# Expert weights fetched in fewer, larger requests, with two input chunks joined into one of 4 MB

## The edit

The w1/w0 chunks 1 and 2 are stored side by side and fetched as one (4 MB in bf16); the w2 chunks are fetched in two pairs (2 MB each), both with one buffer, so w2's chunk 0 loses its second one. The moments of the requests and the blocks in which they are live move: the joined input chunks are fetched after chunk 2 of an expert's third block (or its last), chunk 3 after that of the second block (before: chunk 3 in the first, 2 in the second, 1 in the third). In the head, the statistics of tiles 4 to 7 are taken in two pairs, and two of the first weight requests wait for a later point of the attention.

```diff
-        if t == 2:
-            o += [("LS", i) for i in range(4, 8)] + [("NW", 4, 4)]
+        if t in (2, 4):
+            o += [("LS", t + 2), ("LS", t + 3), ("NW", t + 2, 2)]
...
-    wad = [[wex[:, (36 * q + 8 * i) * KB:(36 * q + 8 * i + 8) * KB] for i in range(3)] for q in range(2)]
-    wbd = [wex[:, (36 * q + 24) * KB:(36 * q + 28) * KB] for q in range(2)]
+    wad12 = [wex[:, 36 * q * KB:(36 * q + 16) * KB] for q in range(2)]
+    wad3 = [wex[:, (36 * q + 16) * KB:(36 * q + 24) * KB] for q in range(2)]
     sa0 = wex[:, 28 * KB:36 * KB]
-    sbn = [None] + [sb(f"sb{n}", [128, 4 * KB], BF16, (128 + 8 * (n - 1)) * KB) for n in (1, 2, 3)]
+    sbp = [sb(f"sb{n}", [128, 8 * KB], BF16, (120 + 16 * n) * KB) for n in range(2)]
...
         def y_step(s):
             b, nn = divmod(s, 4)
-            t.wait_ge(d_b[nn], 16 + (32 if nn == 0 else 16) * b)
+            if nn % 2 == 0:
+                t.wait_ge(d_b[nn // 2], 16 + 16 * b)
...
-                t.wait_ge(d_a[nn], 16 + (16 if nn == 0 else 32) * b)
+                if nn == 0:
+                    t.wait_ge(d_a0, 16 + 16 * b)
+                elif nn == 1:
+                    t.wait_ge(d_a12, 16 + 32 * b)
+                elif nn == 3:
+                    t.wait_ge(d_a3, 16 + 32 * b)
...
-                for i in range(3):
-                    v.tensor_scalar(out=an, in0=lc, scalar1=float(i), scalar2=None, op0=ALU.is_equal)
-                    if i:
-                        v.scalar_tensor_tensor(out=tmp, in0=lc, scalar=float(i), in1=last, op0=ALU.is_lt, op1=ALU.mult)
+                for i in range(2):
+                    v.tensor_scalar(out=an, in0=lc, scalar1=float(i + 1), scalar2=None, op0=ALU.is_equal)
+                    v.scalar_tensor_tensor(out=tmp, in0=lc, scalar=float(i + 1), in1=last, op0=ALU.is_lt, op1=ALU.mult)
...
-        for n in (1, 2, 3):
-            g.dma_start(out=wad[0][n - 1], in_=wa_in[n][0:128, :]).then_inc(d_a[n], 16)
-            if n == 1:
-                g.dma_start(out=wbd[0], in_=wb_in[0][0:128, :]).then_inc(d_b[0], 16)
+        g.wait_ge(s_av, 45)
+        g.dma_start(out=wad12[0], in_=wa12_in[0:128, :]).then_inc(d_a12, 16)
+        g.wait_ge(s_av, 55)
+        g.dma_start(out=wad3[0], in_=wa3_in[0:128, :]).then_inc(d_a3, 16)
         g.wait_ge(s_g, len(GEV))
-        for n in (1, 2, 3):
-            g.dma_start(out=sbn[n][:], in_=wb_in[n][0:128, :]).then_inc(d_b[n], 16)
+        for n in range(2):
+            g.dma_start(out=sbp[n][:], in_=wb_in[n][0:128, :]).then_inc(d_b[n], 16)
...
             if b + 1 < NB:
                 g.wait_ge(s_h0, 4 * b + 1)
-                rows(sa0, wa_in[0], idx_s, b, d_a[0])
+                rows(sa0, wa0_in, idx_s, b, d_a0)
             if b:
                 g.wait_ge(s_y, 4 * b - 2)
-                rows(sbn[1][:], wb_in[1], idx_s, b - 1, d_b[1])
-            if b + 1 < NB:
-                g.wait_ge(s_h0, 4 * b + 2)
-                for q in range(2):
-                    rows(wad[q][0], wa_in[1], idx_d[2][q], b, d_a[1])
-            if b:
-                g.wait_ge(s_y, 4 * b - 1)
-                rows(sbn[2][:], wb_in[2], idx_s, b - 1, d_b[2])
+                rows(sbp[0][:], wb_in[0], idx_s, b - 1, d_b[0])
...
             if b + 1 < NB:
                 g.wait_ge(s_h0, 4 * b + 3)
                 for q in range(2):
-                    rows(wad[q][1], wa_in[2], idx_d[1][q], b, d_a[2])
+                    rows(wad12[q], wa12_in, idx_d[1][q], b, d_a12)
             if b:
                 g.wait_ge(s_y, 4 * b)
-                rows(sbn[3][:], wb_in[3], idx_s, b - 1, d_b[3])
+                rows(sbp[1][:], wb_in[1], idx_s, b - 1, d_b[1])
                 scatter(b - 1)
             if b + 1 < NB:
                 g.wait_ge(s_h0, 4 * b + 4)
                 for q in range(2):
-                    rows(wad[q][2], wa_in[3], idx_d[0][q], b, d_a[3])
-                g.wait_ge(s_y, 4 * b + 1)
-                for q in range(2):
-                    rows(wbd[q], wb_in[0], idx_d[2][q], b, d_b[0])
+                    rows(wad3[q], wa3_in, idx_d[0][q], b, d_a3)
```

More of the change, by code:

```diff
@@ L129, in build_program @@
     wp_in = nc.dram_tensor("wp", [128, 8192], F32, kind="ExternalInput")
-    wa_in = [nc.dram_tensor(f"wa{n}", [NE * 128, 8192], F32, kind="ExternalInput") for n in range(4)]
-    wb_in = [nc.dram_tensor(f"wb{n}", [NE * 128, 4096], F32, kind="ExternalInput") for n in range(4)]
+    wa0_in = nc.dram_tensor("wa0", [NE * 128, 8192], F32, kind="ExternalInput")
+    wa12_in = nc.dram_tensor("wa12", [NE * 128, 16384], F32, kind="ExternalInput")
+    wa3_in = nc.dram_tensor("wa3", [NE * 128, 8192], F32, kind="ExternalInput")
+    wb_in = [nc.dram_tensor(f"wb{n}", [NE * 128, 8192], F32, kind="ExternalInput") for n in range(2)]
     b2p_in = nc.dram_tensor("b2p", [9, D], F32, kind="ExternalInput")
@@ L169, in build_program @@
     idx_s = perm("idx_s", [128, NB], I32)
-    idx_d = [[perm(f"idx_d{i}{q}", [128, NB], I32) for q in range(2)] for i in range(3)]
+    idx_d = [[perm(f"idx_d{i}{q}", [128, NB], I32) for q in range(2)] for i in range(2)]
     tok_g = perm("tok_g", [128, NB], I32)
@@ L239, in build_program @@
     D0A, D1A = base, base + 72 * KB
-    wex = sb("wex", [128, 64 * KB], BF16, 0)
-    wad = [[wex[:, (36 * q + 8 * i) * KB:(36 * q + 8 * i + 8) * KB] for i in range(3)] for q in range(2)]
-    wbd = [wex[:, (36 * q + 24) * KB:(36 * q + 28) * KB] for q in range(2)]
+    wex = sb("wex", [128, 60 * KB], BF16, 0)
+    wad12 = [wex[:, 36 * q * KB:(36 * q + 16) * KB] for q in range(2)]
+    wad3 = [wex[:, (36 * q + 16) * KB:(36 * q + 24) * KB] for q in range(2)]
     sa0 = wex[:, 28 * KB:36 * KB]
-    sbn = [None] + [sb(f"sb{n}", [128, 4 * KB], BF16, (128 + 8 * (n - 1)) * KB) for n in (1, 2, 3)]
+    sbp = [sb(f"sb{n}", [128, 8 * KB], BF16, (120 + 16 * n) * KB) for n in range(2)]
     bt = sb("bt", [128, 1024], F32, OTH + 6 * KB)
@@ L285, in build_program @@
     d_wp = sem("d_wp")
-    d_a = [sem(f"d_a{n}") for n in range(4)]
-    d_b = [sem(f"d_b{n}") for n in range(4)]
+    d_a0 = sem("d_a0")
+    d_a12 = sem("d_a12")
+    d_a3 = sem("d_a3")
+    d_b = [sem(f"d_b{n}") for n in range(2)]
     d_xr = [sem(f"d_xr{i}") for i in range(3)]
@@ L506, in dyn @@
             t.reg_add(r, rp, off)
-            v = bass.RuntimeValue.of_register_unchecked(r, min_val=base, max_val=base + 128 * KB - 1024,
+            v = bass.RuntimeValue.of_register_unchecked(r, min_val=base, max_val=base + 120 * KB - 1024,
                                                         guaranteed_mod_val=0, out_of_modulus=2)
@@ L518, in y_step @@
                 for h in range(2):
[L519 to L523, removed]
+                    o = (nn % 2) * 4096 + j * 1024 + h * 512
+                    rhs = sbp[nn // 2][:, o:o + 512]
                     m = t.matmul(psav[h][:], acT[s % 2][:, j * 128:(j + 1) * 128], rhs,
@@ L817, in dve_program @@
             elif n == "RT3" and it[1] == 5:
-                for i in range(3):
-                    v.tensor_scalar(out=an, in0=lc, scalar1=float(i), scalar2=None, op0=ALU.is_equal)
-                    if i:
-                        v.scalar_tensor_tensor(out=tmp, in0=lc, scalar=float(i), in1=last, op0=ALU.is_lt, op1=ALU.mult)
-                        v.drain()
-                        v.tensor_tensor(an, an, tmp, ALU.add)
+                for i in range(2):
+                    v.tensor_scalar(out=an, in0=lc, scalar1=float(i + 1), scalar2=None, op0=ALU.is_equal)
+                    v.scalar_tensor_tensor(out=tmp, in0=lc, scalar=float(i + 1), in1=last, op0=ALU.is_lt, op1=ALU.mult)
+                    v.drain()
+                    v.tensor_tensor(an, an, tmp, ALU.add)
                     v.drain()
@@ L939, in act_program @@
                 ti = it[1]
-                s.wait_ge(s_st, 2 if ti < 2 else 4 if ti < 4 else ti // 4 * 4 + 4)
+                s.wait_ge(s_st, ti // 2 * 2 + 2 if ti < 8 else ti // 4 * 4 + 4)
                 if ti >= 10:
@@ L1124, in pool_program @@
             gather(b)
-        g.dma_start(out=sa0, in_=wa_in[0][0:128, :]).then_inc(d_a[0], 16)
-        for n in (1, 2, 3):
-            g.dma_start(out=wad[0][n - 1], in_=wa_in[n][0:128, :]).then_inc(d_a[n], 16)
-            if n == 1:
-                g.dma_start(out=wbd[0], in_=wb_in[0][0:128, :]).then_inc(d_b[0], 16)
+        g.dma_start(out=sa0, in_=wa0_in[0:128, :]).then_inc(d_a0, 16)
+        g.wait_ge(s_av, 45)
+        g.dma_start(out=wad12[0], in_=wa12_in[0:128, :]).then_inc(d_a12, 16)
+        g.wait_ge(s_av, 55)
+        g.dma_start(out=wad3[0], in_=wa3_in[0:128, :]).then_inc(d_a3, 16)
         g.wait_ge(s_g, len(GEV))
-        for n in (1, 2, 3):
-            g.dma_start(out=sbn[n][:], in_=wb_in[n][0:128, :]).then_inc(d_b[n], 16)
+        for n in range(2):
+            g.dma_start(out=sbp[n][:], in_=wb_in[n][0:128, :]).then_inc(d_b[n], 16)
         g.wait_ge(s_ao, 64)
@@ L1215, in host_layout @@
     w2 = f(L0_ffn_w2).transpose(0, 2, 1).reshape(NE, 4, 4, 128, 1024)
```

(4 more changed lines are left out.)

## What the kernel has to compute

```python
xn = _layernorm(x, axis=-1)
# windowed attention, 16 heads, windows of 256 queries and 512 keys, then the projection
# mixture of experts on the same xn: E, TOP_K, D, H = (8, 2, 1024, 2048)
logits = xt @ gate_w.T + gate_b
top_v, top_i = jax.lax.top_k(logits, TOP_K)
h0 = jnp.einsum('td,ehd->eth', xt, w0) + b0[:, None, :]
h1 = jnp.einsum('td,ehd->eth', xt, w1) + b1[:, None, :]
act = h0 * jax.nn.silu(h1)
out_all = jnp.einsum('eth,edh->etd', act, w2) + b2[:, None, :]
# the two chosen experts' outputs, weighted by softmax(top_v), are summed
x = x + attention(xn) + experts(xn)
```

## The kernel as it stood

| what | value |
|---|---|
| median of 3 runs | 1520.66 us (1509.66 to 1538.1) |
| the profiled execution | 1504.19 us, span of the slowest core 1502.6 us |
| PE busy in the span | 1284.2 us (85%) |
| software DMA queue, share of 16 engines | 55.2%, 139.98 MB |
| DMA packets | 88107, of them under 512 B 61271 |
| chain that ended last | PE 45%, DMA 18% (wex<-wa,idx_d 9%, wex<-wa,idx_s 6%) |
| indirect requests for weights | 456 |
| PE idle in the eleven worst slices of 20 us, 660 to 1320 us | 59.7 us |

### One profiled run, no edit

The page is one execution under the profiler, slowest core; times in us unless marked ns, Lnnn a source line. Parts: engine busy times, 40 slices in busy tenths (PEclk is TensorE's granted clock), DMA queues, the critical chain, the costliest instruction groups (busy, mean ns, idle before and its releaser), DMA issues.

```text
span 1502.6 us, 27540 instructions; the slowest of 8 cores (1474.0 to 1502.6 us)
## 1 busy us (share of the span) xinstructions
PE 1284.2 (85%) x7514; PEld 619.4 (41%) x7514; DVE 861.8 (57%) x3542; ACT 454.1 (30%) x624; POOL 577.0 (38%) x558
## 2 busy tenths in 40 slices
PE   3798899999338979988997898998898997989996
PEld 1344344444124434434443443443443443434442
DVE  5225668776228756655664555665554664656662
ACT  2223335534226222322231323232222322223232
POOL 1000000000100056664664655665655664656661
PEclk9899999999769999998998999999999998999998
DMA  8825502110992489599678989588978589872221
GB/s 223 188 71 188 135 4 88 52 57 15 202 183 86 104 135 148 99 159 148 111 118 149 181 132 169 96 133 156 177 129 147 98 142 172 137 139 43 36 30 29
DMA packets 88107, 180.73 MB, mean 120 GB/s; under 512 B 61271, under 2 KB 61399, under 8 KB 78368
## 3 DMA queue, kind: packets, MB, share of 16 engines
q0 software_dynamic: 77168, 139.98, 55.2%
q1 hardware_dynamic: 10800, 38.98, 7.7%
HBM read 1592.74 MB, written 33.03 MB: 1082 GB/s over the span
## 4 chain that ended last, share of the span: by engine, by line
PE 45%; DMA 18%; issue 10%; POOL 9%; another core or an unknown queue 7%; DVE 5%; ACT 3%; DVEq 2%; SPq 0%; ACTq 0%; POOLq 0%
PE ps L546 18%; DMA wex<-wa,idx_d 9%; PE psav L524 8%; DMA wex<-wa,idx_s 6%; PE psg L387 6%; POOL wex L1099 5%; PE psg L371 4%; PE psg L439 3%; POOL out L1112 2%; PE ps L465 1%; DVE rc L888 1%; PE psav L488 1%; POOL sb L1099 1%; PE psg L533 1%
## 5 line engine op out<-in xcount | busy, mean ns | idle before, releaser
L546 PE MATMUL ps<-wex,xTb 128*128 (+1 forms) x2496 | 584.4, 389 | 71.7 <-DMA wex<-wa,idx_d 43.6
L546 PEld LDWEIGHTS ps<-wex,xTb 128*128 128x128 bf16 x2496 | 248.7, 100 | 384.3 <-issue 105.4
L921 DVE TENSOR_TENSOR t<-ps,brow 128x512 f32<-128x512 f32 x156 | 107.9, 692 | 355.5 <-PE ps L546 236.2
L1099 POOL DMA_INDIRECT wex<-wa,idx_d x228 | 236.5, 1037 | 177.3 <-PE ps L546 82.9
L1008 ACT ACTIVATE sil<-t 128x512 bf16<-128x512 f32 x156 | 98.7, 633 | 573.7 <-DVE t L921 522.7
L908 DVE STREAM_SHUFFLE brow<-cb 128x128 f32<-128x128 f32 x1248 | 271.3, 294 | 0.0
L524 PE MATMUL psav<-sb,acT 128*128 128x512 bf16 x936 | 220.9, 379 | 0.0
L972 ACT ACTIVATE exp<-ps,c_shift 128x1024 bf16<-128x1024 f32 (+1 forms) x128 | 128.8, 1059 | 156.9 <-PE ps L465 156.1
L1099 POOL DMA_INDIRECT sb<-wb,idx_s x114 | 112.7, 989 | 107.7 <-remote 60.1
L932 DVE TENSOR_TENSOR act<-t,sil 128x512 bf16<-128x512 f32 x156 | 108.1, 693 | 35.5 <-issue 34.5
L387 PE MATMUL psg<-xnT,wqk 128*128 128x512 bf16 x512 | 118.5, 387 | 6.2 <-DVE lraw L676 5.6
(11 more groups left out here) (162 smaller groups left out, 974.2 us busy)
## 6 DMA issues: line engine op xcount, KB each, us to landing
xs<-x SPq DMA_DIRECT2D x16, 512.0 KB, 6.1
xTc<-xTc SPq DMA_DIRECT2D x8, 1024.0 KB, 6.0
ob<-x SPq DMA_DIRECT2D x16, 512.0 KB, 3.9
out<-ob SPq DMA_DIRECT2D x16, 512.0 KB, 2.7
wex<-wa POOLq DMA_DIRECT2D x4, 2048.0 KB
xn_scratch<-xnr SPq DMA_DIRECT2D x16, 256.0 KB, 6.6
wqk<-wqk POOLq DMA_DIRECT2D x8, 512.0 KB, 15.3
wex<-wa,idx_d POOLq DMA_INDIRECT x228
```

Of the source, the lines that this page charges most:

```text
L546: m = t.matmul(dst, xTb[b % 2][:, k * 128:(k + 1) * 128], rhs, start=k == 0, stop=k == 7)
L921: v.tensor_tensor(t1[s % 2][:], ph1[s % 2], brow[s % 2][0][:], ALU.add).then_inc(s_t1, 1)
L1099: g.indirect_dma_start(out=out, out_offset=None, in_=table[:], in_offset=bass.IndirectOffsetOnAxis(ap=idx[:, b:b + 1], axis=0), bounds_che ...
```

## A guess before measuring

It took TensorE, with some 80 us lost to late weights, as the bound. Terms of +112, +10, -80 and -5 summed to +37 us on runs of 1510 to 1521, giving 1554 us, between 1508 and 1595.

## Measured

New time over old: 1.0185, so slower.

| | before | after |
|---|---|---|
| median of 4 runs | 1529.38 us (1509.66 to 1546.73) | 1543.4 us (1540.88 to 1544.8) |
| ratio to before, 95% interval | | 1.0185 (1.0117 to 1.0252) |
| span of the slowest core in the profile | 1502.6 us | 1542.4 us |
| median span of cores 0 to 3 | 1476.3 us | 1529.0 us |
| median span of cores 4 to 7 | 1494.0 us | 1531.7 us |

The account below looks back on a forecast made before the run.

Parts of the forecast that it names:

- The joined load has 13.5 us, takes 27, and TensorE stops seven times for 13.5 us, with 2.5 for the restart: Expert changes: the joined 4 MB input load lands 13.5 us late at each of seven, plus slow restarts, costing 112 us.
- The joined w2 loads just miss, 10 us in all: Expert stage: the joined 2 MB output loads have 15 us each and just miss, costing 10 us in all.
- The old stops mostly vanish, -80 us: Expert stage: the old stops for late weights mostly vanish because requests are spread better, saving 80 us.
- Fewer empty requests and the split statistics at the start give back 5: Fewer empty requests, and split statistics at the start, where PE waited 8.65 us, give back 5 us.
- The queue delivers the joined load in 20 us: Expert changes, strongest opposing case: an emptier queue delivers in 20 us, each stop is 6.5 us, time about 1505 us.

## Looking back

### Why the prediction was right on the time, and where its sum was not

**The cause of the slowdown.** The expert stage got 87 us longer (942.1 to 1029.3 us on cores 0 to 3), and nearly all of that is TensorE waiting for weights: its idle time before them went from 60.2 to 144.3 us (119.8 before the products with w1 and w0, 24.5 before those with w2). 49 of the 87 us come from the joining: with chunks 1 and 2 fetched separately again, the first a step earlier, the stage took 1000.9 us; with w2 in four loads again, 999.7 us; with both, 980.3 us. For the input load it is the later request that costs, not the size by itself: with chunks 1 and 2 fetched separately but both at the joined load's moment, and w2 still in pairs, the stage took 1037.1 us. The other 34 to 38 us are what is left over. They probably hang on the blocks in which loads are live: a kernel with the old live blocks and the same front took 945.9 us and was idle for 69.1 us before the w1/w0 products, against 94.9 us in the kernel with 980.3 us. There, chunks 1, 2 and w2's chunk 0 all fall in an expert's third block; the old choice puts chunk 3 in the first, chunk 2 in the second, and only chunk 1 and w2's chunk 0 in the third. No kernel changed that choice alone, so this share is not isolated.

**"The joined load has 13.5 us, takes 27, and TensorE stops seven times for 13.5 us, with 2.5 for the restart": right.** The trace has seven stops of 15.2 us, loads of 23.7 to 29.2 us, and 1.4 to 2.7 us for a restart (5.0 to 6.3 us for sixteen matmuls that take 3.6). That is 106.6 + 7 x 2 = 121 us, against 112. The 27 us rested on a guess, that about 3 of the 14.89 us of a 2 MB load don't grow with its size; the median of 26.57 us for 4 MB fits it (2 x 14.89 - 26.57 = 3.2), though the two loads had different company in the queue.

**"The joined w2 loads just miss, 10 us in all": right in kind, too small.** It was 28.9 us in twelve waits on the slowest core; these loads took 14.8 to 18.3 us where 15 were allowed for, so this term was sized at a third.

**"The old stops mostly vanish, -80 us": right in kind, a little high.** They were 60.2 us of idle and some 20 for restarts, and what remains in the new kernel, apart from the joined load and w2, is 8.5 us. The sum for the stage was thus +42, and it measured +87 on cores 0 to 3. On the slowest core the three terms were short by 9, 19 and 8.5 us, which gives +79; the last 8 us were not traced.

**"Fewer empty requests and the split statistics at the start give back 5": this is the step that failed.** It gave back 30 us, and not by what was named. With the two new waits for a later point of attention taken out, the start of the stage went back from 480.3 to 509.5 us and the kernel took 1576.59 us; with these waits put into the old kernel it took 1475.55 us, 0.976 of its time, and started the stage at 481.6 us. Before, 9 MB of weights were requested at once at 380 us, and the rows of the residual, which VectorE needs to free attention's outputs, came late: one request for them, issued at 378.59 us, landed 30.69 us later, where those outside that stretch take 3.5 to 5.7 us, and TensorE stood still for 22.05 and 22.33 us. Both waits stood in the diff and both stops in the trace; the prediction looked at neither. The regrouped statistics, on which it set its 5 us, turned one stop of 8.65 us into two of 5.18 and 4.77 us, which is no gain.

**Why the time still came out: luck.** The forecast was +37 us (its 1554 lies between 1510 + 37 and 1521 + 37), the slowest core's span moved by +39.8 (1502.6 to 1542.4) and the ratio says +1.85%, some 28 us, so the chance of 0.60 was put on a slowdown of over 2% that the measurement doesn't establish. Two errors cancel: the stage was under-counted by 45 us on cores 0 to 3, the front's gain by 25. Part of the difference lies in the metric: before the change, cores 4 to 7 took 16.5 us more in the stage than cores 0 to 3 (958.6 to 942.1), and they set the time; after it, there is no such difference (1028.3 to 1029.3), so the slowest core lost less than the median one. On cores 4 to 7 the stage grew by 70 us and the front shrank by 32, so there the two errors, 28 and 27 us, cancel almost exactly. The difference between the two halves of the chip goes with the number of GpSimd's indirect requests per block: with 14 it is 16 to 20 us in the kernel before, without and with spaced first loads, and 37 in the kernel with both regroupings undone (14 to 40 us between the spans in its four quickest timed runs); with 12 it is 4.6; with 11 it is 0 to 5 in three kernels; with 9 it is -1 to 3 in two. Core 5 of the kernel before and then of the one with w2 in four loads, for waits that the trace can't put down to an engine:

```profile
DVE t L921 <- remote: 99.0, 30, 4.2
POOL sb L1099 <- remote: 60.1, 33, 2.2
ACT xTb L1015 <- remote: 47.4, 14, 5.0
```
```profile
POOL sb L1109 <- remote: 27.9, 14, 2.1
...
DVE t L931 <- remote: 8.3, 3, 2.8
```

Both are from 520 to 1440 us. In the kernel before each of cores 4 to 7 has 179 to 308 us of such waits there and none of cores 0 to 3 has any; in the kernel after no core has more than 14.6 us of them. Fewer requests go with less of it; what makes it, and why on this die alone, stays open.

**"The queue delivers the joined load in 20 us", the way to about 1505 us: did not come.** Its quickest delivery on the chain of core 0 was 23.70 us. The Trainium skill, "DMA: Bandwidth & Descriptors", section "Bandwidth", asks for transfers of 1 MiB and more for 75% of the peak. All of these loads are past that size. No run here shows that peak; what they show is that size had little left to give: 2 MB in 14.89 us is 141 GB/s of bf16 arriving, and 4 MB in 26.57 us, the median, is 158. The join had some 12% of the rate to win and a deadline to lose.

### What to carry to other kernels

A load is paid for by its deadline: set the time from its request to the wait that covers it against its size and all that stands ahead of it in its queue, empty requests included, since an empty request behind 4 MB was counted 25 us after it was issued. Joining loads moves the request to the later of two moments and the wait to the earlier; here, where each load was already 1 or 2 MB, it won a tenth of the rate and cost 49 us. And when a diff holds several edits, price each waiting line in it: two waits that spaced prefetches away from residual rows were worth 29 us here, the only part of the change that was shown to gain time.

### What was not expected of the hardware

In the kernel with chunks 1 and 2 fetched separately, moving one w2 request ahead of one input load in GpSimd's queue cut TensorE's idle time before the w2 products from 93.2 to 41.1 us and raised that before the w1/w0 products from 21.5 to 79.8 us: the wait was handed on, and the stage got 21 us longer. And with 14 indirect requests per block, cores 4 to 7 of the chip were 16 to 20 us slower over a stage of 950 us than cores 0 to 3, at the same granted clock (medians 0.961 and 0.961 in the kernel before with spaced loads), while with 9 they were within 3 us of each other.
